# A transformer layer on eight cores: divisor as a ninth column, one far tile summed by TensorE, last exponents straight from the scores, and expert and feed-forward outputs in token layout

## The chip, the cores and the metric

The kernel runs on the 8 cores of one Trainium2 chip. Each core computes 256 of the 2048 tokens and exchanges nothing with the others. The metric is the device time of the slowest core in microseconds (us). The engines are PE (TensorE), DVE (VectorE), ACT (ScalarE), POOL (GpSimd) and SP, which here only issues transfers. Each engine runs its instructions in the order of the program; semaphores hold one engine back until another has got far enough.

## The reference

Attention and a mixture of experts both read the normalised input, and their outputs are added to it. Cut to what matters:

```python
xn = layernorm(x)                                   # 2048 tokens, 128 channels
# attention block on xn: 16 heads of 8 channels
scores = q . shift(k, d) * scale + pos_bias         # d = 0..32 (near), 48 64 96 128 192 (far)
alpha = softmax(scores over the 38 offsets)
flat = sum(alpha * shift(v, d));  gate = sigmoid(h @ gate_w + gate_b)
x1 = xn + (flat * gate) @ out_w + out_b
attn = x1 + gelu(layernorm2(x1) @ fc1_w + fc1_b) @ fc2_w + fc2_b
# experts on xn: 8 of them, each token's best 2 are weighted by the softmax w
up, g = the two halves of xn @ gate_up[e] + bias, clipped at 7
moe = sum over e of w[e] * (((up + 1) * g * sigmoid(1.702 g)) @ down[e] + down_bias[e])
out = x + attn + moe
```

## The kernel before, in words

A core holds its 256 tokens as two tiles of 128 (`OWN_TILES`) and 256 tokens ahead of them as a halo. The program is one straight list per engine, written out by hand; there is no planner.

**Near attention.** Eight blocks of 32 queries, two to a PSUM bank, so four banks `b` (`SC_BANKS`). For each bank DVE takes the negated maximum of the scores (`near_max`, L554), adds it to the scores while moving them out of PSUM (`near_shift`, L559), ACT takes the exponent in place (`near_weights`, L405), DVE transposes 32x32 blocks (`near_transpose`, L565), and PE multiplies by the values (`near_values`, L870). The value operand `vbd` holds for every group of four heads 32 columns of values and four columns of ones, which give the sum of the exponents (the divisor).

**Far attention.** The keys and values of the five far offsets lie in `kvf`, shifted by transfers. POOL multiplies queries by keys, one token tile at a time (`far_scores`, L297); DVE sums over the 8 channels (L624), takes the maximum (L630), joins it with the near maximum (L635) and writes the shifted scores to `expo` (L636, L638). ACT takes one exponent over all of it (L448). Then tile 1 goes to DVE (product L642, sum over the five offsets L662) and tile 0 to POOL (product L303, three additions L307 to L309 into `ofar`). DVE scales the near part (L651, L654), adds near and far divisors (L646, L659), divides (L665, L672).

**The rest.** PE transposes the attention output (L907), DVE multiplies by the gate (`mix_t`, L690), PE applies `out_w` in token layout (L915) and once more in channel layout into the common sum (L918). For each expert PE computes two halves (L829), ACT evacuates them (L410, L416), DVE clips `up` (`clip`, L570; the first two by POOL, L333) and multiplies (`times_gate`, L580), POOL multiplies by the token's expert weight (`times_weight`, L315, tile `act_w`) and PE adds the expert up in bank `B_ACC` (L842). After the attention output, DVE computes the second layernorm (L698 to L714), PE the feed-forward layer (L932, L941), DVE adds everything up (L725, L730) and two transfers store the output. All of this output part has the channels on the partitions and the 256 tokens along the row.

The list of DVE around the second layernorm is `x1` (L698), statistics (L702, L705), `clip(5)`, `clip(6)`, reciprocal (L710), `times_gate(5)`, the two normalised tiles `z2` (L714). POOL at that time runs its eight `times_weight`.

Of the kernel before, what the change touches and what calls it, by code (L numbers as in the profile page):

```python
# [5 lines left out]
CORES = 8  # L6
# [7 lines left out]
BLOCK = 32  # L14
# [5 lines left out]
VB = BLOCK + J  # L20
# [38 lines left out]
N_L = C_OBR + D  # L59


def build(nc, x_own, x_halo, xt, first_consts, w_first, w_gate, late_consts, router, gate_up, down, down_bias, fc1, fc2, out_w, out, w_rows):
# [3 lines left out]
    with ExitStack() as ctx:  # L66
# [9 lines left out]
        xt_sb = sb("xt_sb", [128, OWN])  # L76
# [17 lines left out]
        out_bias = sb("out_bias", [128, 1])  # L94
# [18 lines left out]
        base = sb("base", [128, OWN])  # L113
# [19 lines left out]
        lfar = sb("lfar", [128, OWN_TILES, HEADS])  # L133
        lsum = sb("lsum", [128, OWN_TILES, HEADS])
        linv = sb("linv", [128, OWN_TILES, HEADS])
        ofar = sb("ofar", [128, OWN_TILES, D])
# [21 lines left out]
        y_t = sb("y_t", [128, OWN])  # L158
# [3 lines left out]
        def bank(b, c0=0, c1=512):  # L162
# [10 lines left out]
        O_NEAR = bank(B_O, 0, OWN_TILES * HG * VB).rearrange("p (t n) -> p t n", t=OWN_TILES)  # L173
        N_TOK = bank(B_NTOK, 0, OWN_TILES * HEADS).rearrange("p (t n) -> p t n", t=OWN_TILES)

        names = ("xo_in xh_in wa_in wg_in cl_in warm_done opened band_done kbd_dve kbd_act ca_in wr_in gu_in0 gu_in1 down_in db_in fc1_in fc2_in outw_in xt_in stored "
# [4 lines left out]
                 "far_pv ofar0_done ofar1_done o_sum linv_done lnear_done lfar_done lsum_done o_ps o_done o_tr mix_done attn_ps x1_read stats2 sd2_done rs2_done z2_done z2_tr h2_a "  # L181
                 "h2_b fc1_ps hid_done fc2_ps outs_ps sum_done y_done w_tr wt_done w_stored wrep_in0 wrep_in1 gu_ps u_done th_done "
                 "u_clip u_clip_pool gu_act act_done base_done xnb_done").split()
        S = {n: sem(n) for n in names}

        with nc.Block() as block:

            @block.sync
            def _(sp):
# [8 lines left out]
                sp.dma_start(xt_sb[:], xt).then_inc(S["xt_in"], 16)  # L198
# [28 lines left out]
                sp.dma_start(out[:, 128:], y_t[:, 128:]).then_inc(S["stored"], 16)  # L227
# [3 lines left out]
            def _(pool):  # L231
# [27 lines left out]
                P.tensor_tensor(out_bias[:], cb[:, C_OB:C_OB + 1], cb[:, C_F2B:C_F2B + 1], ALU.add)  # L259
                P.tensor_scalar(up_bias[:], gub[:, 1, :], 1.0, None, ALU.add).then_inc(S["consts_done"], 1)  # L260
                link(P.memset(vbd[:], 0.0))
                for j in range(J):
                    last = P.memset(vbd[32 * j:32 * j + 32, :, :, BLOCK + j], 1.0)
                    if j < J - 1:
                        link(last)
# [17 lines left out]
                pool.wait_ge(S["xt_in"], 16)  # L283
                pool.wait_ge(S["xnt_done"], 1)
                P.tensor_tensor(base[:], xt_sb[:], xn_t[:], ALU.add).then_inc(S["base_done"], 1)
# [15 lines left out]
                def far_values(t):  # L301
                    pool.wait_ge(S["expo_done"], 1)
                    link(P.tensor_tensor(heads_prod[:, t],  # L303
                                    expo[:, t, 0:NFAR, :].unsqueeze(3).to_broadcast([128, NFAR, HEADS, HD]),
                                    kvf[:, 4 * t + 2:4 * t + 2 + NFAR, 1, :].rearrange("p f (h d) -> p f h d", d=HD), ALU.mult))
                    terms = heads_prod[:, t]
                    link(P.tensor_tensor(terms[:, 0:2], terms[:, 0:2], terms[:, 2:4], ALU.add))  # L307
                    link(P.tensor_tensor(terms[:, 0], terms[:, 0], terms[:, 1], ALU.add))
                    P.tensor_tensor(ofar[:, t, :].rearrange("p (h d) -> p h d", d=HD), terms[:, 0], terms[:, 4], ALU.add  # L309
                                    ).then_inc(S["ofar0_done"], 1)  # L310
# [25 lines left out]
                far_values(0)  # L336
                for e in range(EXPERTS):
                    times_weight(e)
# [67 lines left out]

# [64 lines left out]
            def _(dve):  # L471
# [195 lines left out]
                def far_add(t):  # L667

                    V.tensor_tensor(o[:, t, :], o[:, t, :], ofar[:, t, :], ALU.add).then_inc(S["o_sum"], 1)
# [356 lines left out]
```

## Time and profile before

| | |
|---|---|
| median of 3 runs (range) | 46.06 us (45.98 to 48.19) |
| profiled execution: its own time | 46.14 us |
| its span on the slowest core (core 4) | 44.4 us; the eight cores 43.6 to 44.4 |
| busy: PE, DVE, ACT, POOL | 36.0 (81%), 32.9 (74%), 27.2 (61%), 25.7 (58%) us |
| granted clock of PE in the 40 slices | 9 tenths or more in each |
| chain that ended last, by engine | DVE 50%, PE 20%, issue 9%, DMA 8%, POOL 4%, ACT 3% |

The profiled execution took 46.14 us, of which 44.4 lie between the first and the last instruction of core 4. Busy shares say how full an engine is, not that it sets the end; that is read from the chain of waits, which is followed back from the last instruction. "issue" is time in which nothing shown was waited for. Where two instructions of an engine overlap a little in a timeline, the next one began before the first had wholly ended.

### The profile page before, as it was taken

To read this page: it belongs to the slowest core of one execution; us is meant where nothing else is said; L and a number is where in the kernel's file an instruction comes from. 1 tells how busy PE (TensorE), PEld (TensorE's weight loads), DVE (VectorE), ACT (ScalarE), POOL (GpSimd) and SP (SyncE) were. 2 spreads that over 40 slices of the span, in tenths; PEclk is the share of its full clock that TensorE was granted. 3 is DMA by queue.
4 is the path that set the end of the run, shared out by engine and by line. 5 is a ranking of instruction groups with operands and counts; after the bars stand their busy time and mean duration, and the time that the engine had idled before them with its cause. 6 is when DMAs were issued, how large, how long until landed. Compare 5 with 4: busy or idle time off the path is not lost.

```text
span 44.4 us, 1033 instructions; the slowest of 8 cores (43.6 to 44.4 us)
## 1 busy us (share of the span) xinstructions
PE 36.0 (81%) x360; PEld 25.1 (57%) x360; DVE 32.9 (74%) x92; ACT 27.2 (61%) x59; POOL 25.7 (58%) x46
## 2 busy tenths in 40 slices
PE   0999749999997899779999956949988928999800
PEld 0331135698885869378699626617944224889700
DVE  2000995979969899999999799999999998304310
ACT  0930218979859697972960799995892864690000
POOL 5700058987006799999999299816799266510000
PEclk9999999999999999999999999999999999999999
DMA  0299797699806988968710788841000000000021
GB/s 0 66 268 214 225 239 148 155 182 267 360 30 143 269 237 208 78 89 304 254 46 17 288 270 259 163 144 52 15 0 0 7 0 0 15 0 0 0 65 54
DMA packets 3622, 5.69 MB, mean 128 GB/s; under 512 B 528, under 2 KB 2592, under 8 KB 3616
## 3 DMA queue, kind: packets, MB, share of 16 engines
q1 hardware_dynamic: 3328, 5.42, 47.5%
q10 hardware_dynamic: 288, 0.20, 1.8%
q8 instruction: 3, 0.05, 0.7%
q14 instruction: 3, 0.02, 0.2%
HBM read 4.55 MB, written 0.14 MB: 106 GB/s over the span
## 4 chain that ended last, share of the span: by engine, by line
DVE 50%; PE 20%; issue 9%; DMA 8%; POOL 4%; ACT 3%; POOLq 0%; DVEq 0%
DMA xo<-in_x_own 8%; PE ps L932 4%; DVE prob_t L565 4%; PE ps L941 4%; DVE sfar L624 4%; DVE th L580 3%; PE ps L842 3%; DVE nmax L554 3%; DVE ofar L662 3%; DVE kvf L543 2%; DVE kbd L537 2%; PE ps L752 2%; DVE z L714 2%; PE ps L829 2%; DVE prod L642 2%
## 5 line engine op out<-in xcount | busy, mean ns | idle before, releaser
L829 PE MATMUL ps<-xn_t,gu 128*128 128x256 f32 x32 | 8.1, 391 | 0.8 <-ACT th L410 0.8
L315 POOL TENSOR_TENSOR act_w<-th,w_rep 128x256 f32<-128x256 f32 x8 | 6.2, 786 | 3.7 <-DVE th L580 3.7
L829 PEld LDWEIGHTS ps<-xn_t,gu 128*128 128x128 f32 x32 | 5.7, 189 | 1.9 <-issue 1.2
L739 PE MATMUL ps<-warm 128*128 128x512 bf16 x12 | 4.7, 533 | 1.2 <-DVE warm L483 1.2
L842 PE MATMUL ps<-act_w,down_sb 128*128 128x256 f32 x16 | 4.7, 399 | 0.3 <-POOL act_w L315 0.2
L795 PE MATMUL ps<-kbd,qm 128*128 128x256 f32 x16 | 3.9, 388 | 0.4 <-ACT ps L360 0.4
L416 ACT ACTIVATE up<-ps,up_bias 128x256 f32<-128x256 f32 x8 | 3.8, 486 | 0.7 <-PE ps L829 0.7
L580 DVE SCALAR_TENSOR_TENSOR th<-th,up 128x256 f32<-128x256 f32 x8 | 4.1, 545 | 0.1
L410 ACT ACTIVATE th<-ps,wa 128x256 f32<-128x256 f32 x8 | 3.7, 494 | 0.0
L842 PEld LDWEIGHTS ps<-act_w,down_sb 128*128 128x128 f32 x16 | 2.7, 189 | 1.7 <-POOL act_w L315 1.5
L405 ACT ACTIVATE prob<-prob 128x512 f32<-128x512 f32 x4 | 2.5, 631 | 1.8 <-DVE prob L559 1.7
L739 PEld LDWEIGHTS ps<-warm 128*128 128x128 bf16 x12 | 1.4, 128 | 3.7 <-issue 1.6
L795 PEld LDWEIGHTS ps<-kbd,qm 128*128 128x128 f32 x16 | 2.9, 189 | 1.0 <-ACT qm L389 0.6
L297 POOL TENSOR_TENSOR prod<-q_tok,kvf 128x640 f32<-128x640 f32 x2 | 3.1, 1557 | 0.1
L870 PE MATMUL ps<-vbd,prob_t 128*32 128x36 f32 x128 | 2.5, 200 | 0.6 <-ACT vbd L424 0.6
L870 PEld LDWEIGHTS ps<-vbd,prob_t 128*32 128x32 f32 x128 | 2.2, 112 | 1.3 <-ACT vbd L424 0.9
L495 DVE BATCH_NORM_STATS2 stats<-xo 128x6 f32<-128x128 f32 x2 | 0.5, 284 | 3.3 <-DMA xo<-in_x_own 3.3
L565 DVE STREAM_TRANSPOSE prob_t<-prob 128x512 f32<-128x512 f32 x4 | 2.8, 694 | 0.0
L559 DVE TENSOR_TENSOR prob<-ps,nmax 128x512 f32<-128x512 f32 x4 | 2.7, 673 | 0.0
L554 DVE TENSOR_REDUCE nmax<-ps 128x8 f32<-128x512 f32 x4 | 2.7, 668 | 0.0
L303 POOL TENSOR_TENSOR prod<-expo,kvf 128x640 f32<-128x640 f32 x1 | 1.9, 1865 | 0.9 <-ACT expo L448 0.9
L570 DVE TENSOR_SCALAR up<-up 128x256 f32<-128x256 f32 x6 | 2.4, 405 | 0.0
(138 smaller groups left out, 82.3 us busy)
## 6 DMA issues: line engine op xcount, KB each, us to landing
gu<-in_gate_up SPq DMA_DIRECT2D x2, 512.0 KB, 8.1
w_rep<-w_rows SPq DMA_DIRECT2D x2, 512.0 KB, 5.8
kvf<-kvf SPq DMA_DIRECT2D x3, 192.0 KB, 3.0
down_sb<-in_down SPq DMA_DIRECT2D x1, 512.0 KB, 6.8
fc_sb<-in_fc SPq DMA_DIRECT2D x2, 256.0 KB, 6.8
ca<-in_first_consts SPq DMA_DIRECT2D x1, 256.0 KB, 5.0
wa<-in_w_first SPq DMA_DIRECT2D x1, 211.0 KB, 4.3
cl<-in_late_consts SPq DMA_DIRECT2D x1, 196.0 KB, 6.1
```

Of the source, the lines that this page charges most:

```text
L297: P.tensor_tensor(heads_prod[:, t], q_tok[:, t, :].rearrange("p (h d) -> p h d", d=HD).unsqueeze(1).to_broadcast([128, NFAR, HEADS, HD]), ...
L315: P.tensor_tensor(act_w[:, e, :], th[:, e, :], w_rep[:, e, :], ALU.mult).then_inc(S["act_done"], 1)
L410: A.activation(th[:, e, :], bank(B_GU[e % len(B_GU)], 0, OWN), ACT.Gelu_apprx_sigmoid, bias=col(C_GU + 2 * e)).then_inc(S["th_done"], 1)
L416: A.activation(up[:, e, :], bank(B_GU[e % len(B_GU)], OWN, 2 * OWN), ACT.Identity, bias=up_bias[:, e:e + 1]).then_inc(S["u_done"], 1)
L554: V.tensor_reduce(nmax[:, SC_BLOCKS * b:SC_BLOCKS * b + SC_BLOCKS, :], sc[b], AX.X, ALU.max, negate=True).then_inc(S["near_max"], 1)
L565: V.transpose(prob_t[:, SC_BLOCKS * b:SC_BLOCKS * b + SC_BLOCKS].rearrange("p s g w -> p (s g w)"), prob[:, b, :]).then_inc(S["probt_done" ...
L580: V.scalar_tensor_tensor(out=th[:, e, :], in0=th[:, e, :], scalar=TOP, in1=up[:, e, :], op0=ALU.min, op1=ALU.mult).then_inc(S["gu_act"], 1)
L739: last = E.matmul(bank(b), warm[:, 0:128], warm[:], start=True, stop=True, skip_group_check=True)
L795: last = E.matmul(sc[b][:, i].rearrange("p g w -> p (g w)"), qm[:, s].rearrange("p j r -> p (j r)"), kbd[:, :, BLOCK * s:BLOCK * s + WINDO ...
L829: last = E.matmul(bank(B_GU[e % len(B_GU)], OWN * half, OWN * half + OWN), gu[:, e, INNER * half:INNER * half + INNER], xn_t[:], start=Tru ...
L842: return E.matmul(bank(B_ACC, 0, OWN), down_sb[:, e, :], act_w[:, e, :], start=False, stop=(e == EXPERTS - 1), skip_group_check=True)
L870: last = E.matmul(O_NEAR[32 * g:32 * g + 32, t, VB * hg:VB * hg + VB], prob_t[:, s, hg, BLOCK * half:BLOCK * half + BLOCK], vbd[:, s + hal ...
```

## The change

1. **Ninth column.** `vbd` has its columns ordered head by head, eight values and a one, so that numerator and divisor of a head stand beside each other. DVE scales all 288 columns in one operation, and the far products carry the exponent itself as ninth element: ACT writes the far exponents into `prod[..., HD]`. The separate divisor sums (L646, L651, L659) go.
2. **One far tile by TensorE.** Tile 0's five products are added up by PE with an identity as the stationary operand (`far_sum`, bank `B_NTOK`) instead of by POOL. DVE makes three of the five products and POOL two. Tile 1 stays on DVE, now with nine columns. The exponent is two instructions.
3. **Last exponents straight from the scores.** For bank 3, `near_shift` goes; ACT takes the exponent of the scores in PSUM with the negated maximum as its bias, eight instructions of 64 columns (`last_weights`). The copy of the router weights `w_t` now comes ahead of it, `up_out(0)` behind.
4. **Token layout.** `experts_out` and the last feed-forward product swap their operands, and each expert takes two products of 128 columns. The residual sum is `rest` = x1 + x + fc2 bias (POOL, between `times_weight(4)` and `times_weight(5)`), so the second use of `out_w` (L918), the load of the transposed input `xt` and the tile `base` go. The late constants get 128 columns more (`xf` reads them).

```diff
-VB = BLOCK + J
+HN = HD + 1
+VB = J * HN
...
-                sp.dma_start(xt_sb[:], xt).then_inc(S["xt_in"], 16)
...
-                P.tensor_tensor(out_bias[:], cb[:, C_OB:C_OB + 1], cb[:, C_F2B:C_F2B + 1], ALU.add)
...
-                P.tensor_tensor(base[:], xt_sb[:], xn_t[:], ALU.add).then_inc(S["base_done"], 1)
+                P.tensor_tensor(xf[:], xo[:, 0:OWN_TILES * D].rearrange("p (t n) -> p t n", t=OWN_TILES),
+                                cl[:, C_F2R:C_F2R + D].unsqueeze(1).to_broadcast([128, OWN_TILES, D]), ALU.add
+                                ).then_inc(S["xf_done"], 1)
...
-                def far_values(t):
-                    pool.wait_ge(S["expo_done"], 1)
-                    link(P.tensor_tensor(heads_prod[:, t],
...
+                def far_values():
+                    pool.wait_ge(S["far_exp"], 1)
+                    P.tensor_tensor(heads_prod[:, 0, 3:5],
+                                    prod[:, 0, 3:5, :, HD].unsqueeze(3).to_broadcast([128, 2, HEADS, HD]),
+                                    kvf[:, 5:7, 1, :].rearrange("p f (h d) -> p f h d", d=HD), ALU.mult
+                                    ).then_inc(S["far_pv_pool"], 1)
...
-                far_values(0)
-                for e in range(EXPERTS):
+                far_values()
+                for e in range(5):
+                    times_weight(e)
+                pool.wait_ge(S["xf_done"], 1)
+                pool.wait_ge(S["x1_read"], 1)
+                P.tensor_tensor(rest[:], x1[:], xf[:], ALU.add).then_inc(S["rest_done"], 1)
+                for e in range(5, EXPERTS):
                     times_weight(e)
...
+                def last_weights():
+                    b = SC_BANKS - 1
+                    act.wait_ge(S["near_max"], b + 1)
+                    for i in range(SC_BLOCKS):
+                        for g in range(HG):
+                            c0 = WINDOW * (HG * i + g)
+                            k = SC_BLOCKS * b + i
+                            last = A.activation(prob[:, b, c0:c0 + WINDOW], sc[b][:, i, g, :], ACT.Exp,
+                                                bias=nmax[:, k, g:g + 1])
+                    last.then_inc(S["near_exp"], 1)
...
-                A.activation(expo[:], expo[:], ACT.Exp).then_inc(S["expo_done"], 1)
+                A.activation(prod[:, :, :, :, HD], expo[:, :, 0:NFAR, :], ACT.Exp).then_inc(S["far_exp"], 1)
+                A.activation(expo[:, :, NFAR, :], expo[:, :, NFAR, :], ACT.Exp).then_inc(S["expo_done"], 1)
...
                 near_max(3)
-                near_shift(3)
                 near_transpose(2)
...
+                far_values(0, 3)
+                far_values(1, NFAR)
                 dve.wait_ge(S["expo_done"], 1)
...
+                V.tensor_tensor(o_sum[:], O_NEAR.rearrange("p t (h n) -> p t h n", n=HN),
+                                expo[:, :, NFAR, :].unsqueeze(3).to_broadcast([128, OWN_TILES, HEADS, HN]), ALU.mult
+                                ).then_inc(S["near_part"], 1)
+                dve.wait_ge(S["far_pv"], 2)
+                V.tensor_reduce(ofar[:], prod[:, 1].rearrange("p f h n -> p h n f"), AX.X, ALU.add).then_inc(S["ofar_done"], 1)
+                dve.wait_ge(S["near_part"], 1)
+                dve.wait_ge(S["far_sum_ps"], 1)
+                V.tensor_tensor(o_sum[:, 0], o_sum[:, 0], FAR_SUM.rearrange("p (h n) -> p h n", n=HN), ALU.add
+                                ).then_inc(S["o_add"], 1)
+                dve.wait_ge(S["ofar_done"], 1)
+                V.tensor_tensor(o_sum[:, 1], o_sum[:, 1], ofar[:], ALU.add).then_inc(S["o_add"], 1)
+                clip(3)
+                dve.wait_ge(S["o_add"], 2)
+                V.reciprocal(linv[:], o_sum[:, :, :, HD]).then_inc(S["linv_done"], 1)
...
-                V.scalar_tensor_tensor(out=base[:], in0=bank(B_ACC, 0, OWN), scalar=out_bias[:], in1=base[:], op0=ALU.add,
-                                       op1=ALU.add).then_inc(S["sum_done"], 1)
+                V.tensor_tensor(rest[:], bank(B_ACC, 0, OWN_TILES * D).rearrange("p (t c) -> p t c", c=D), rest[:], ALU.add
+                                ).then_inc(S["sum_done"], 1)
...
                 def experts_out(e):
                     pe.wait_ge(S["act_done"], e + 1)
-                    return E.matmul(bank(B_ACC, 0, OWN), down_sb[:, e, :], act_w[:, e, :], start=False,
-                                    stop=(e == EXPERTS - 1), skip_group_check=True)
+                    for t in range(OWN_TILES):
+                        last = E.matmul(bank(B_ACC, D * t, D * t + D), act_w[:, e, 128 * t:128 * t + 128], down_sb[:, e, :],
+                                 start=False, stop=False, skip_group_check=True)
+                    return last
+
+                def far_sum():
+
+                    pe.wait_ge(S["expo_sh"], 1)
+                    pe.wait_ge(S["far_pv"], 1)
+                    pe.wait_ge(S["far_pv_pool"], 1)
+                    for f in range(NFAR):
+                        last = E.matmul(FAR_SUM, ident, prod[:, 0, f].rearrange("p h n -> p (h n)"), start=(f == 0),
+                                        stop=(f == NFAR - 1), skip_group_check=True)
+                    last.then_inc(S["far_sum_ps"], 1)
...
                 open_sum()
+                far_sum()
                 experts_in(5)
...
-                E.matmul(bank(B_ACC, 0, OWN), outw[:], mix_t[:], start=False, stop=False, skip_group_check=True)
...
-                        last = E.matmul(bank(B_FC2[t], 0, 128), fc2_sb[:, f, :], hid[:, f, 128 * t:128 * t + 128],
+                        last = E.matmul(bank(B_FC2[t], 0, D), hid[:, f, 128 * t:128 * t + 128], fc2_sb[:, f, :],
```

The order of DVE from the last bank's maximum to the division, before (the names are tiles; `ps` is PSUM):

```order
L554 TENSOR_REDUCE nmax<-ps 128x8
L559 TENSOR_TENSOR prob<-ps,nmax 128x512
L565 STREAM_TRANSPOSE prob_t<-prob 128x512
L624 TENSOR_REDUCE sfar<-prod 128x80
L565 STREAM_TRANSPOSE prob_t<-prob 128x512
L624 TENSOR_REDUCE sfar<-prod 128x80
...
L642 TENSOR_TENSOR prod<-expo,kvf 128x80x8
L646 TENSOR_REDUCE lfar<-expo 128x32
L651 TENSOR_TENSOR lsum<-ps,expo 128x32
L654 TENSOR_TENSOR o<-ps,expo 128x128 x2
L659 TENSOR_TENSOR lsum<-lsum,lfar 128x32
L662 TENSOR_REDUCE ofar<-prod 128x128
```

and with the change:

```order
L565 TENSOR_REDUCE nmax<-ps 128x8
L576 STREAM_TRANSPOSE prob_t<-prob 128x512
L634 TENSOR_REDUCE sfar<-prod 128x80
L576 STREAM_TRANSPOSE prob_t<-prob 128x512
L634 TENSOR_REDUCE sfar<-prod 128x80
...
L653 TENSOR_TENSOR prod<-prod,kvf 128x48x8
L653 TENSOR_TENSOR prod<-prod,kvf 128x80x8
L662 TENSOR_TENSOR o_sum<-ps,expo 128x288
L666 TENSOR_REDUCE ofar<-prod 128x144
L669 TENSOR_TENSOR o_sum<-o_sum,ps 128x144
```

The fourth shift has left the list, so the last transpose, still behind the first far sum, waits for ACT alone; the products are two instead of one, and the divisor operations are gone. On POOL the second half of the list was

```order
L333 TENSOR_SCALAR up<-up 128x256 x2
L303 TENSOR_TENSOR prod<-expo,kvf 128x80x8
L307 TENSOR_TENSOR prod<-prod 128x32x8
L308 TENSOR_TENSOR prod<-prod 128x16x8
L309 TENSOR_TENSOR ofar<-prod 128x128
L315 TENSOR_TENSOR act_w<-th,w_rep 128x256 x8
```

and is now

```order
L328 TENSOR_SCALAR up<-up 128x256 x2
L302 TENSOR_TENSOR prod<-prod,kvf 128x32x8
L310 TENSOR_TENSOR act_w<-th,w_rep 128x256 x5
L336 TENSOR_TENSOR rest<-x,xf 128x256
L310 TENSOR_TENSOR act_w<-th,w_rep 128x256 x3
```

Four operations on the far values became one smaller one, and an addition of 256 columns stands between the fifth and the sixth expert.

## Rows read from the trace of the kernel before

**Rows 1.** Chain of waits, core 4: start us, length us, what.
```profile
12.13 0.09 DVE logit L586
...
24.69 0.37 ACT expo L448
...
29.61 0.30 DVE o L672
...
39.36 0.86 PE ps L842 x4
40.22 1.80 PE ps L941 x16
```
**Rows 2.** DVE's timeline: start us, length us, line, operation, out<-in, shapes, count.
```profile
19.34 0.65 DVE L554 TENSOR_REDUCE nmax<-ps 128x8 f32<-128x512 f32 x1
...
22.04 0.70 DVE L565 STREAM_TRANSPOSE prob_t<-prob 128x512 f32<-128x512 f32 x1
22.66 0.86 DVE L624 TENSOR_REDUCE sfar<-prod 128x80 f32<-128x720 f32 x1
```
**Rows 3.** ACT by line and shape: count | busy us, mean ns | idle.
```profile
L416 ACT ACTIVATE up<-ps,up_bias 128x256 f32<-128x256 f32 x8 | 3.8, 486 | 0.7 <-PE ps L829 0.7
L405 ACT ACTIVATE prob<-prob 128x512 f32<-128x512 f32 x4 | 2.5, 631 | 1.8 <-DVE prob L559 1.7
L389 ACT ACTIVATE qm<-ps,q_bias,q_scale 128x128 f32<-128x128 f32 x4 | 1.6, 451 | 0.0
L448 ACT ACTIVATE expo<-expo 128x192 f32<-128x192 f32 x1 | 0.4, 362 | 1.8 <-DVE expo L638 1.8
```
**Rows 4.** ACT's timeline, three masked copies one behind the other.
```profile
12.78 1.15 ACT L389 ACTIVATE qm<-ps,q_bias,q_scale 128x128 f32<-128x128 f32 x3
```
**Rows 5.** POOL's timeline, the second tile of far scores.
```profile
20.47 1.55 POOL L297 TENSOR_TENSOR prod<-q_tok,kvf 128x640 f32<-128x640 f32 x1
```
**Rows 6.** Timeline of DVE and POOL, where far products begin.
```profile
25.09 0.82 DVE L642 TENSOR_TENSOR prod<-expo,kvf 128x640 f32<-128x640 f32 x1 [0.22 <-ACT expo L448]
25.20 1.86 POOL L303 TENSOR_TENSOR prod<-expo,kvf 128x640 f32<-128x640 f32 x1 [0.88 <-ACT expo L448]
```
**Rows 7.** Timeline of DVE and POOL, two expert products and a weighting.
```profile
32.09 0.41 DVE L580 SCALAR_TENSOR_TENSOR th<-th,up 128x256 f32<-128x256 f32 x1
32.25 0.84 POOL L315 TENSOR_TENSOR act_w<-th,w_rep 128x256 f32<-128x256 f32 x1 [0.36 <-DVE th L580]
32.43 0.94 DVE L580 SCALAR_TENSOR_TENSOR th<-th,up 128x256 f32<-128x256 f32 x1
```
**Rows 8.** DVE by line and shape.
```profile
L662 DVE TENSOR_REDUCE ofar<-prod 128x128 f32<-128x640 f32 x1 | 1.3, 1256 | 0.0
L730 DVE TENSOR_TENSOR y_t<-ps,base 128x128 f32<-128x128 f32 x2 | 0.6, 291 | 0.9 <-PE ps L941 0.9
L654 DVE TENSOR_TENSOR o<-ps,expo 128x128 f32<-128x128 f32 x2 | 0.5, 276 | 0.0
L665 DVE RECIPROCAL linv<-lsum 128x32 f32<-128x32 f32 x1 | 0.3, 333 | 0.0
```
**Rows 9.** PE's timeline, the opening of the common sum.
```profile
25.46 0.69 PE L838 MATMUL ps<-w_t,db 8*128 8x256 f32 x2
```
**Rows 10.** Timeline of DVE and POOL around the second layernorm.
```profile
33.29 0.41 DVE L698 TENSOR_TENSOR x<-ps,xn_b 128x256 f32<-128x256 f32 x1
...
33.92 0.72 POOL L315 TENSOR_TENSOR act_w<-th,w_rep 128x256 f32<-128x256 f32 x1
...
34.43 0.36 DVE L570 TENSOR_SCALAR up<-up 128x256 f32<-128x256 f32 x1
34.71 0.28 DVE L570 TENSOR_SCALAR up<-up 128x256 f32<-128x256 f32 x1
```
**Rows 11.** Late constants: SP's timeline, issue start and length.
```profile
3.06 0.43 SPq L196 DMA_DIRECT2D cl<-in_late_consts  x1
```
**Rows 12.** DMA issues: count, KB, us from issue to landing.
```profile
cl<-in_late_consts SPq DMA_DIRECT2D x1, 196.0 KB, 6.1
```

More of the change, by code:

```diff
@@ L58, with build @@
 C_OBR = C_FAR + OWN_TILES * NFAR * HEADS
-N_L = C_OBR + D
-def build(nc, x_own, x_halo, xt, first_consts, w_first, w_gate, late_consts, router, gate_up, down, down_bias, fc1, fc2, out_w, out, w_rows):
+C_F2R = C_OBR + D
+N_L = C_F2R + D
+def build(nc, x_own, x_halo, first_consts, w_first, w_gate, late_consts, router, gate_up, down, down_bias, fc1, fc2, out_w, out, w_rows):
     fp32 = mybir.dt.float32
@@ L112, in build @@
         xn_t = sb("xn_t", [128, OWN])
-        base = sb("base", [128, OWN])
+        xf = sb("xf", [128, OWN_TILES, D])
+        rest = sb("rest", [128, OWN_TILES, D])
         kbd = sb("kbd", [128, HG, BLOCK + OWN])
@@ L226, in _ @@
                 sp.wait_ge(S["y_done"], 2)
-                sp.dma_start(out[:, 128:], y_t[:, 128:]).then_inc(S["stored"], 16)
+                sp.dma_start(out[128:, :], y_t[:, 1, :]).then_inc(S["stored"], 16)
                 sp.wait_ge(S["stored"], 16 * 2)
@@ L262, in _ @@
                 for j in range(J):
-                    last = P.memset(vbd[32 * j:32 * j + 32, :, :, BLOCK + j], 1.0)
+                    last = P.memset(vbd[32 * j:32 * j + 32, :, :, HN * j + HD], 1.0)
                     if j < J - 1:
@@ L423, in head_values_out @@
                     for j in range(J):
-                        A.copy(vbd[32 * j:32 * j + 32, :, :, HD * j:HD * j + HD],
+                        A.copy(vbd[32 * j:32 * j + 32, :, :, HN * j:HN * j + HD],
                                V_HEADS[32 * j:32 * j + 32].rearrange("p b (g d) -> p b g d", g=HG)).then_inc(S["v_done"], 1)
@@ L467, in _ @@
                 act.wait_ge(S["y_done"], 1)
-                A.dma_start(out[:, 0:128], y_t[:, 0:128]).then_inc(S["stored"], 16)
+                A.dma_start(out[0:128, :], y_t[:, 0, :]).then_inc(S["stored"], 16)
             @block.vector
@@ L673, in divide @@
+                dve.wait_ge(S["linv_done"], 1)
+                for t in (1, 0):
+                    V.tensor_tensor(o[:, t, :].rearrange("p (h d) -> p h d", d=HD), o_sum[:, t, :, 0:HD],
                                     linv[:, t, :].unsqueeze(2).to_broadcast([128, HEADS, HD]), ALU.mult
                                     ).then_inc(S["o_done"], 1)
-                dve.wait_ge(S["ofar1_done"], 1)
-                far_add(1)
-                clip(3)
-                dve.wait_ge(S["linv_done"], 1)
@@ L729, in _ @@
                     dve.wait_ge(S["fc2_ps"], t + 1)
-                    V.tensor_tensor(y_t[:, 128 * t:128 * t + 128], bank(B_FC2[t], 0, 128), base[:, 128 * t:128 * t + 128],
-                                    ALU.add).then_inc(S["y_done"], 1)
+                    V.tensor_tensor(y_t[:, t, :], bank(B_FC2[t], 0, D), rest[:, t, :], ALU.add
+                                    ).then_inc(S["y_done"], 1)
             @block.tensor
@@ L994, in late_consts @@
         return np.concatenate([sel, before, rows(a["L0_ffn_router_bias"]),
-                               (far if core else far_start).reshape(128, -1), rows(a["L0_attn_out_b"])], axis=1)
+                               (far if core else far_start).reshape(128, -1), rows(a["L0_attn_out_b"]), rows(a["L0_attn_fc2_b"])], axis=1)
     shared = {
@@ L1024 @@
     r = run_bass_kernel_spmd(nc, in_maps, core_ids=list(range(CORES)))
-    return np.concatenate([r.results[c]["y"].T for c in range(CORES)]).reshape(1, TOKENS, D)
+    return np.concatenate([r.results[c]["y"] for c in range(CORES)]).reshape(1, TOKENS, D)
```

81 lines of the change are left out of this document (24 added, 57 removed).

## The prediction, made before the result was known

> **What bounds the kernel now.** I read the span and the chain of waits first, then the timelines of the engines on the chain, and the tables by line and shape for durations. In the chain [rows 1] the reader is to see that from the near scores to the second layernorm the path runs down DVE's list, with one visit to ACT, the far exponent at 24.69, and that the last piece is PE: the two last experts (0.86 us) and the feed-forward product (1.80 us). So a change in the middle is worth what it takes out of DVE's list, provided that DVE doesn't wait for something else instead. The granted clock is full throughout, so PE's terms need no second price.
>
> I sum against the profiled execution, 46.14 us (a span of 44.4 and 1.74 around it); the median of the runs shown is 46.06, 0.08 lower. A change under 2%, 0.92 us, is what I call no change: about what a measurement of this kernel can tell.
>
> **Term 1, the last exponents: -0.07.** DVE loses a shift of 512 columns. What matters is when the last transpose can start, since the second far sum stands right behind it: the two start 0.62 us apart [rows 2]. Today they start at 22.04 and 22.66. In the change the transpose waits for ACT's eight exponents, and these wait for the maximum, which ends at 19.34 + 0.65 = 19.99 [rows 2].
>
> - One exponent: with a bias per partition an ACT instruction of 256 columns takes 0.486 us; between 192 and 512 columns a column costs (0.631 - 0.362) / 320 = 0.84 ns [rows 3]. For 64 columns that is 0.486 - 192 x 0.84 ns = 0.325 us.
> - Eight of them: three of 0.451 us take 1.15 together [rows 3, 4], so the step is 0.35 and they overlap by 0.10. The step here is 0.225, and eight take 7 x 0.225 + 0.325 = 1.90 us.
> - From 20.03 they end at 21.93; the transpose starts at about 21.97 and the second far sum at 22.59, 0.07 earlier than today.
>
> So nearly all of the removed shift turns into a wait of DVE for ACT. Both ends: with no overlap at all, eight take 2.60, the sum starts at 23.29, and the term is +0.63; on the other side the sum can't start before POOL's second product, which ends at 20.47 + 1.55 = 22.02 [rows 5], so the term is at least -0.56 with 0.08 for the handing over. I take the overlap of [rows 4], the nearest row with a bias per partition.
>
> The Trainium skill (ScalarE: Activation LUTs, What ACT_TABLE_LOAD costs) gives an ACTIVATE with a pointer bias as about 280 ns + 0.833 ns per column, overlapping by about 93 ns. By it eight take an estimated 7 x 0.240 + 0.333 = 2.01 us and this term is +0.04 instead of -0.07; the masked copies here overlap by 0.10, which agrees.
>
> **Term 2, from the far exponent to the divided output: +0.12.** Today it runs from 24.69 to 29.61 + 0.30 = 29.91 [rows 1], 5.22 us. I count the new list from the exponent's start.
>
> - The exponent over 160 instead of 192 columns: 0.362 - 32 x 0.84 ns = 0.335 [rows 3]. DVE's first product starts 0.04 later, at 0.37 (today 25.09 - 24.69 = 0.40 after 0.362).
> - DVE's product of 384 columns: 640 take 0.82 [rows 6], 128 take 0.276 [rows 8], so a column costs 1.06 ns and 384 take 0.55. It ends at 0.92.
> - POOL starts its 256 columns 0.11 behind DVE, as today [rows 6]. [rows 7] show what two such instructions do to each other: POOL's weighting, begun at 32.25, ended at 33.09, 0.59 after DVE's first product (32.50); DVE's second, begun at 32.43, ended only at 33.37, 0.28 after POOL, and took 0.94 instead of 0.41. They pass in turns, and the second DVE product lets POOL go first. So POOL ends at 0.92 + 0.59 = 1.51.
> - DVE's second product, 640 columns, needs 0.82 less the 0.13 that the blocked one saved (0.41 - 0.28): it ends at 2.20. This is the wait that the change adds in the middle, about 0.54.
> - Scaling 288 columns: 0.276 + 160 x 1.06 ns = 0.45; neighbours overlap by 0.08 [rows 2], so 2.12 to 2.57.
> - The sum over five offsets: 640 columns take 1.256 [rows 8], 720 take 1.41: 2.49 to 3.90. The divisors' five columns per head come in here.
> - Two additions of 144 columns, 0.31 each by the 0.291 for 128 [rows 8]: 3.82 to 4.13 and 4.05 to 4.36. The clip, 0.28 [rows 10], to 4.56; the reciprocal, 0.333 [rows 8], from 4.48 to 4.81; the divisions, 0.30 each [rows 1] and a step of 0.21, from 4.83 to 5.34. That is 0.12 more than 5.22.
>
> PE's sum of tile 0 stays beside this. PE is free at 25.46 + 0.69 = 26.15 [rows 9], 1.46 in this count, and has POOL's product at 1.56. Sixteen passes of 128 columns take 1.80 [rows 1], so the ten of 144 take 1.27, and it is ready by about 3.0, before the first addition at 3.82. Behind it on PE are two experts, eight passes of 256 columns, 1.72 by [rows 1]; they end at about 4.7, before the first division ends at 5.12, so the transposes that wait there lose nothing. If that cover of 0.4 went, each excess would land on the path less the two expert products that DVE does meanwhile.
>
> Bounds: if the two engines didn't block each other, the list would be 0.54 shorter, -0.42. If POOL had to let both DVE products pass, it would end at 2.25, PE at about 3.7, and the first addition would still start near 3.8. Upward, a strided exponent or more turns of POOL: +0.4.
>
> **Term 3, the residual addition on POOL: +0.54.** `rest` waits for `x1`, which ends at 33.29 + 0.41 = 33.70 [rows 10], while POOL is in its fourth weighting; the fifth runs from 33.92 to 34.64. So the addition comes up at 34.64, exactly where DVE has `clip(5)` and `clip(6)`, and both stand before the reciprocal and `z2`. [rows 10] show that a clip waits as well: the one begun at 34.43 ended 0.15 after POOL's weighting, and took 0.36; the next, alone, ended at 34.99 after 0.28. Taking turns, `clip(5)` ends at 34.79, POOL's 256 columns end 0.59 later [rows 7], at 35.38, and `clip(6)` 0.15 after them, at 35.53 instead of 34.99. `times_gate(5)`, the sixth weighting and `z2` follow in the same order as now, so 0.54 is carried on to the second layernorm and all that hangs on it. Bounds: 0 if the addition finds a gap, 0.9 if it blocks a second DVE instruction as well.
>
> **Term 4, token layout on PE: +0.04.** The last two experts are eight passes of 128 columns instead of four of 256: 8 x 1.80 / 16 = 0.90 against 0.86 [rows 1]. The feed-forward product has as many passes of the same shape as before.
>
> **At nothing:** the dropped L918, since PE waits for POOL's weightings right behind it; without that it would gain its two passes, 0.43 by the 0.86. The dropped first loads and the longer constants: these are issued at 3.06 and land 6.1 later [rows 11, 12], at 9.2; a third more bytes add at most 2.0, 11.2, and DVE reads them at 12.13 [rows 1]; without that cover the excess would be the cost. `xf` takes the place of `base` with the same shape. The copy of the router weights comes earlier, into ACT's wait. DVE's final addition and the stores keep their size.
>
> **Sum:** -0.07 + 0.12 + 0.54 + 0.04 = +0.63, 46.77, say **46.8 us**: a little slower, within 2%.
>
> **The rivals.**
>
> - *Only one of the two blockings happens.* If the middle runs free, the sum is -0.07 - 0.42 + 0.54 + 0.04 = +0.09, **46.2**. For it: POOL's far product may be ready a little later and find both DVE products done. Against it: [rows 7]. Chance 0.22.
> - *Faster than before: neither blocks.* -0.07 - 0.42 + 0 + 0.04 = -0.45, **45.7**. For it: the addition on POOL falls into a gap if the fifth weighting ends 0.35 later or `clip(6)` comes first. Against it: in [rows 7, 10] each waiting engine got its turn. Chance 0.17.
> - *ACT decides.* The eight small exponents read PSUM, each waits for the one before, and don't overlap: +0.63 + 0.12 + 0.54 + 0.04 = +1.33, **47.5**. The point from which it loses anything is a step of 0.235 (22.66 - 0.62 - 0.04 - 20.03 = 1.97 for all eight); the forecast has 0.225. Against it: all neighbouring ACT rows overlap. Chance 0.13.
> - *Something not seen,* chance 0.08, and my forecast as it stands, 0.40.
>
> The range 45.5 to 47.3 holds the forecast with its bounds, both cases without a blocking, and leaves out most of ACT's case and the far ends. Faster by over 2% (below 45.14) needs no blocking and a term 1 near its lower end, or a gain that I don't see: 0.12. Slower by over 2% (above 46.98) is ACT's case and the upper side of the forecast's own terms, since 46.8 lies close under the line: 0.28. Within 2%: 0.60.
>
> **What would show it.** Term 1: DVE idle for about 0.5 us before the last transpose, put down to ACT, and the second far sum starting about where it does now. Term 2: the 640-column product taking 1.3 us instead of 0.82, with POOL's product inside it. Term 3: `clip(6)` taking 0.7 to 0.8 beside `rest`. Term 4: the chain's end unchanged in its pieces. The prediction is wrong in term 2 if that product takes 0.8, in term 3 if `rest` starts before 34.4 or after `z2`, and as a whole if DVE waits for PE's sum.

## The result, and the profile after

The changed kernel takes 49.11 us, the median of 4 runs (48.29 to 51.68), beside 46.11 us for the kernel before in the same session (45.98 to 48.19). The ratio is 1.047, with a 95% interval of 1.031 to 1.064: **slower**, and outside the forecast range. The ratio leaves out executions in which one die was over 1% slower than the other or the time was over 1.5% above the kernel's fastest, so it stands for about 46.11 x 1.047 = 48.3 us rather than for the median. The profiled execution took 48.29 us.

The top of its page, with the span, the busy times, and the granted clock in 40 slices of the span (9 is full):

```profile
span 46.5 us, 1086 instructions; the slowest of 8 cores (44.1 to 46.5 us)
PE 38.7 (83%) x386; PEld 29.0 (62%) x386; DVE 33.0 (71%) x88; ACT 28.5 (61%) x67; POOL 23.6 (51%) x43
PEclk9999999999999999999999999999999955599999
```

Three slices near the end show 5 where before there were only 9s. The same execution core by core:

```profile
core 0: 45.8 us, clock 0.963
core 1: 46.4 us, clock 0.963
core 2: 46.4 us, clock 0.963
core 3: 44.6 us, clock 1.000
core 4: 44.1 us, clock 1.000
core 5: 45.9 us, clock 0.963
core 6: 44.4 us, clock 1.000
core 7: 46.5 us, clock 0.963
```

There are two kinds of core, and no die is all of one kind. Those at full clock took 44.1 to 44.6 us, where the cores of before took 43.6 to 44.4; those at 0.963 took 45.8 to 46.5. The end of the chain of waits on core 7 (start, us, what) shows where:

```profile
34.79 0.34 DVE up L581 x2
35.14 0.60 issue
36.13 1.01 DVE z L709 x2
37.18 0.58 PE ps L935 x2
37.76 0.85 PE ps L842 x4
38.62 2.88 PE ps L943 x8
41.50 0.89 PE ps L842 x8
42.40 1.80 PE ps L952 x16
44.22 0.29 DVE y_t L725
```

Eight passes of L842 take 0.89 us at 41.50, but four take 0.85 at 37.76: the same instruction at half speed. The same holds for the first feed-forward product, L943, with 2.88. The last product L952 takes 1.80, as in [rows 1]. PE's own list, on core 7 and on core 4, whose clock stayed full (the bracket is the idle time ahead, and who ended it):

```profile
37.18 0.58 PE L935 MATMUL ps<-xo,z 128*128 128x128 f32 x2 [1.49 <-DVE z L709]
38.41 3.09 PE L943 MATMUL ps<-h_t,fc_sb 128*128 128x256 f32 x8
```

```profile
36.10 0.44 PE L935 MATMUL ps<-xo,z 128*128 128x128 f32 x2 [1.49 <-DVE z L709]
37.13 1.96 PE L943 MATMUL ps<-h_t,fc_sb 128*128 128x256 f32 x8
```

Both cores idle for 1.49 us ahead of the second layernorm's transposes, and one pays for it while the other does not: 3.09 against 1.96 us for L943. In the kernel before (core 4) the same stretch is 0.97 us long, PE's longest after the start of the program, and the product behind it runs at full speed:

```profile
36.36 0.44 PE L924 MATMUL ps<-xo,z 128*128 128x128 f32 x2 [0.97 <-DVE z L714]
37.40 1.97 PE L932 MATMUL ps<-h_t,fc_sb 128*128 128x256 f32 x8 [0.16 <-issue]
```

The stretches of core 7 (from:to, length, busy us of PE, weight load, DVE, ACT and POOL, then the granted clock) date the fall:

```profile
30.00:37.00 7.00, 5.01 (x30) 3.89 (x30) 6.93 (x19) 4.76 (x10) 5.42 (x7) 1.00 0.01 3
37.00:38.00 1.00, 0.82 (x5) 0.82 (x6) 0.87 (x4) 0.20 (x1) 0.51 (x2) 0.67 0.00 0
38.00:39.00 1.00, 1.00 (x5) 0.90 (x5) 0.84 (x2) 0.26 (x1) 0.27 (x1) 0.50 0.03 8
41.00:44.00 3.00, 3.00 (x27) 2.94 (x25) 0.71 (x2) 0.91 (x2) 0.00 (x0) 1.00 0.00 0
```

The clock was full until 37, while PE worked 5.01 of 7 us; it fell to 0.50, the lower of its levels of 1.2 and 2.4 GHz, just behind the idle stretch, when PE was busy again, and was full once more from 41.

The predicted signs are there too. DVE's list on core 4, term 1:

```profile
18.42 0.65 DVE L565 TENSOR_REDUCE nmax<-ps 128x8 f32<-128x512 f32 x1
20.93 0.71 DVE L576 STREAM_TRANSPOSE prob_t<-prob 128x512 f32<-128x512 f32 x1 [0.46 <-ACT prob L414]
21.62 0.90 DVE L634 TENSOR_REDUCE sfar<-prod 128x80 f32<-128x720 f32 x1
```

DVE waits 0.46 us for ACT, and the far sum starts 21.62 - 18.42 = 3.20 us after the maximum did; before it was 3.32 [rows 2]. Terms 2 and 3 in the engines' lists of core 7:

```profile
24.78 0.49 ACT L458 ACTIVATE prod<-expo 128x160 f32<-128x160 f32 x1 [1.94 <-DVE expo L648]
25.30 1.77 DVE L653 TENSOR_TENSOR prod<-prod,kvf 128x384 f32<-128x384 f32 x2 [0.35 <-ACT prod L458]
25.42 0.97 POOL L302 TENSOR_TENSOR prod<-prod,kvf 128x256 f32<-128x256 f32 x1 [0.94 <-ACT prod L458]
26.54 1.46 PE L852 MATMUL ps<-prod,xo 128*128 128x144 f32 x10 [0.36 <-POOL prod L302]
34.71 1.10 DVE L581 TENSOR_SCALAR up<-up 128x256 f32<-128x256 f32 x2
34.89 0.77 POOL L336 TENSOR_TENSOR rest<-x,xf 128x256 f32<-128x256 f32 x1
```

Both engines' products overlap from 25.42 on, and DVE's two take 1.77 together. PE's ten passes of the far sum end at 28.00, before DVE wants them at 28.68, so nobody waits there. The two clips take 1.10 us, with `rest` inside them, where they took 0.56 before (34.43 to 34.99, [rows 10]).

The way to the end of the span, core 7 after against core 4 before, both the slowest of their execution; the numbers of before are those of the forecast's working and of [rows 1, 2, 10], and the starts and ends of after are in the lines above or in the same lists:

| stretch of the way | before | after | difference | forecast |
|---|---|---|---|---|
| start to last maximum | 19.34 | 19.30 | -0.04 | 0 |
| last maximum to second far sum (term 1) | 3.32 | 3.40 | +0.08 | -0.07 |
| second far sum to far exponent | 2.03 | 2.08 | +0.05 | 0 |
| far exponent to divided output (term 2) | 5.22 | 5.40 | +0.18 | +0.12 |
| divided output to `x1` | 3.38 | 3.40 | +0.02 | 0 |
| `x1` to normalised tiles `z2` (term 3) | 3.02 | 3.55 | +0.53 | +0.54 |
| `z2` to the last addition (term 4) | 6.03 | 7.38 | **+1.35** | +0.04 |
| sum | 42.34 | 44.51 | +2.17 | +0.63 |

Of the +2.17, 0.82 arose before the end of `z2`, where the forecast had 0.59, and 1.35 behind it. That second part is the clock but for 0.02 to 0.04: by the two chains, L943 takes 0.91 longer (2.88 instead of 1.97), the four passes of L842 0.26 (0.85, instead of 0.43 and a gap of 0.16), the transposes ahead of them 0.14 (0.58 instead of 0.44).

### The profile page after: what moved, and what is told of

Its sections match the earlier page's. It is cut to its first block, busy times and chain, and to the rows that moved or that the text cites. A ratio compares the mean times of both kernels' runs of the same rounds, so it can differ in the third digit from the quotient of the medians.

```text
span 46.5 us, 1086 instructions; the slowest of 8 cores (44.1 to 46.5 us)
## 1 busy us (share of the span) xinstructions
PE 38.7 (83%) x386; PEld 29.0 (62%) x386; DVE 33.0 (71%) x88; ACT 28.5 (61%) x67; POOL 23.6 (51%) x43
## 4 chain that ended last, share of the span: by engine, by line
DVE 37%; PE 24%; ACT 13%; issue 9%; DMA 8%; POOL 4%; POOLq 0%; DVEq 0%
DMA xo<-in_x_own 8%; PE ps L943 6%; PE ps L952 4%; PE ps L842 4%; ACT vbd L435 4%; ACT prob L414 3%; DVE th L591 3%; DVE prod L653 3%; DVE kvf L554 2%; ACT prob L405 2%; DVE kbd L548 2%; DVE z L709 2%; PE ps L747 2%; DVE sfar L634 2%; PE ps L826 2%
## 5 line engine op out<-in xcount | busy, mean ns | idle before, releaser
L734 PE MATMUL ps<-warm 128*128 128x512 bf16 x12 | 5.2, 589 | 1.2 <-DVE warm L494 1.2
L842 PE MATMUL ps<-down_sb,act_w 128*128 128x128 f32 x32 | 5.3, 304 | 0.6 <-POOL act_w L310 0.6
L842 PEld LDWEIGHTS ps<-down_sb,act_w 128*128 128x128 f32 x32 | 4.6, 209 | 1.2 <-POOL act_w L310 1.2
L943 PE MATMUL ps<-h_t,fc_sb 128*128 128x256 f32 x8 | 3.1, 557 | 0.0
L476 ACT ACTIVATE hid<-ps,wa 128x256 f32<-128x256 f32 x4 | 1.9, 476 | 1.9 <-PE ps L943 1.9
```

The costliest lines, as they stand in the source:

```text
L734: last = E.matmul(bank(b), warm[:, 0:128], warm[:], start=True, stop=True, skip_group_check=True)
L842: last = E.matmul(bank(B_ACC, D * t, D * t + D), act_w[:, e, 128 * t:128 * t + 128], down_sb[:, e, :], start=False, stop=False, skip_group ...
L943: E.matmul(bank(B_FC1[f], 0, OWN), fc1_sb[:, 128 * f:128 * f + 128], h2_t[:], start=True, stop=True).then_inc(S["fc1_ps"], 1)
```

## The experiments

The terms were in place; the question was what made the clock fall, on some cores only. Three theories:

- **G, the gap:** term 3 lengthens PE's idle stretch ahead of the second layernorm's transposes from 0.97 to 1.49 us, and that lets the clock fall. Nothing in the new products is needed for it.
- **W, less work:** without L918 PE has less to do in the stretch before.
- **S, the shape:** the token layout's passes of 128 columns load PE differently.

The counts of cores below full clock in all timed executions tell the theories apart better than the times, so they stand together here (a core counts when its mean granted clock is under 0.98; the idle stretches are those of the one profiled execution):

| kernel | longest PE idle stretch there (us) | cores below full clock |
|---|---|---|
| before (three sessions) | 0.97 | 10 of 464, 5 of them in one execution (down to 0.853 there) |
| after | 1.49 | 24 of 48 |
| after, `rest` last | 0.96 | 0 of 80 |
| after, zero products in the gap | 0.42 | 0 of 32 |
| before, one addition on POOL | 1.50 | 24 of 48 |
| before, two operations on DVE | 1.51 | 24 of 48 |
| before without L918 | 0.98 | 2 of 80 |
| `rest` last, all far products on DVE | 0.97 | 2 of 96 |
| second layernorm drawn ahead | 0.91, beside 0.60 and 0.66 | 24 of 96 |
| the same with zero products | 0.66 ahead of L923, 0.17 ahead of L942 | 1 of 96 |

### The residual addition moved behind all weightings

```diff
-                for e in range(5):
+                for e in range(EXPERTS):
                     times_weight(e)
 ...
                 P.tensor_tensor(rest[:], x1[:], xf[:], ALU.add).then_inc(S["rest_done"], 1)
-                for e in range(5, EXPERTS):
-                    times_weight(e)
```

> The changed kernel with POOL's residual addition moved behind its eighth weighting. The changed kernel's profile shows PE at half its granted clock in the feed-forward layer on five of eight cores, after PE had stood idle for 1.49 us ahead of the second layernorm's transposes (0.97 us in the kernel before). Theory G (the longer idle stretch, which comes from the residual addition standing among DVE's clips, lets the clock fall): the stretch goes back to about 0.95 us, the clock stays 1.000 on all cores, and the time is my forecast without its third term, 46.2 us. Theory W (the clock falls because PE has less work in that stretch, the second product with out_w being gone): the clock still falls on several cores, and the time is 48.5 less 0.54, about 48.0. Theory S (products of 128 columns with the activations as stationary operand don't hold the clock): as W.

46.41 us; ratio to before 1.0025 (0.999 to 1.006). PE's list on core 3:

```profile
36.66 0.44 PE L933 MATMUL ps<-xo,z 128*128 128x128 f32 x2 [0.96 <-DVE z L707]
37.69 1.97 PE L941 MATMUL ps<-h_t,fc_sb 128*128 128x256 f32 x8
```

The clips are back at 0.56, the idle stretch at 0.96, L941 at 1.97, and all clocks at full. Moving one POOL instruction takes back the whole loss, and all of the token layout is still in this kernel: S falls, and W with it, since L918 is missing here too. From the end of `z2` to the last addition it takes 36.61 to 42.66, 6.05 us, against 6.03 before, so term 4 by itself is +0.02.

### The gap filled, the delay kept

```diff
+                pe.wait_ge(S["u_done"], EXPERTS)
+                pe.wait_ge(S["th_done"], EXPERTS)
+                zeros(5, 1)
                 pe.wait_ge(S["z2_done"], OWN_TILES)
```

`zeros` multiplies a tile of zeros, here five times 512 columns, into a bank that nobody reads any more.

> The changed kernel with five zero products of 512 bf16 columns on PE, in the idle stretch ahead of the second layernorm's transposes (about 1.07 us of 1.49; they write a bank that is free then). Nothing else moves, so DVE and POOL keep the delay of the residual addition. If the clock is all that my forecast missed, the clock stays 1.000 and the time is the forecast, 46.8 us. Theory G and W both say so. Theory S: the feed-forward layer still runs at half clock on some cores, about 48.5. If something else than the clock costs the time, it stays at 48.5 with the clock at 1.000.

47.20 us; ratio 1.018 (1.012 to 1.024). On core 5:

```profile
34.81 1.10 DVE L581 TENSOR_SCALAR up<-up 128x256 f32<-128x256 f32 x2
35.62 1.24 PE L734 MATMUL ps<-warm 128*128 128x512 bf16 x5
38.32 1.97 PE L946 MATMUL ps<-h_t,fc_sb 128*128 128x256 f32 x8
```

The clips still take 1.10 and `z2` is as late as in the changed kernel; only PE is busy in between, and L946 takes 1.97. This is the case that the forecast priced, full clock and all four terms: its 46.77 is 1.014 times its base, inside the interval. So the loss of the change has two parts: about 0.8 us by the terms (0.5 to 1.1 by the interval), and the rest by the clock.

### One addition on POOL in the kernel before

```diff
-                for e in range(EXPERTS):
+                for e in range(5):
+                    times_weight(e)
+                pool.wait_ge(S["xnb_done"], 1)
+                pool.wait_ge(S["x1_read"], 1)
+                P.tensor_tensor(spare[:], x1[:], xn_b[:], ALU.add).then_inc(S["spare_done"], 1)
+                for e in range(5, EXPERTS):
                     times_weight(e)
```

> The kernel before with one more addition of 256 columns on POOL between the fifth and the sixth weighting, into a tile that nobody reads. Theory G: clip(6) is blocked, the second layernorm comes 0.54 us later, PE stands idle for 1.5 us and the clock falls on several cores: 46.1 + 0.54 + 1.4 = about 48.0. Theories W and S: PE's work is that of before, so the clock stays 1.000 and the time is 46.1 + 0.54 = 46.7.

48.19 us; ratio 1.036 (1.029 to 1.043). On core 2:

```profile
34.50 1.10 DVE L576 TENSOR_SCALAR up<-up 128x256 f32<-128x256 f32 x2
34.68 0.77 POOL L342 TENSOR_TENSOR spare<-x,xn_b 128x256 f32<-128x256 f32 x1
36.98 0.44 PE L930 MATMUL ps<-xo,z 128*128 128x128 f32 x2 [1.50 <-DVE z L720]
```

The old kernel, its layout and L918 untouched, loses most of what the whole change lost through one unused addition in this place. Its clock falls as in the changed kernel, on 24 of 48 cores.

### The kernel before without the second use of `out_w`

```diff
                 last.then_inc(S["attn_ps"], 1)
-                E.matmul(bank(B_ACC, 0, OWN), outw[:], mix_t[:], start=False, stop=False, skip_group_check=True)
                 for e in range(5):
```

> The kernel before without the second product with out_w in channel layout, so the attention output is missing from the final sum (the second layernorm still gets it). Theory W: the clock falls on several cores, 47.5 or more. Theories G and S: nothing waits for that product, the time is 46.1 and the clock 1.000.

46.17 us; ratio 1.001 (0.997 to 1.005). W falls: 2 of 80 cores below full clock, as rare as before. It also shows that L918 was worth nothing in time, as the forecast had it.

### The gap made without POOL

The addition on POOL could have done something else than make DVE late. Here DVE does two more operations of 256 columns between `clip(6)` and the reciprocal, and POOL's list is that of before.

```diff
                 clip(6)
+                V.scalar_tensor_tensor(out=spare[:, 0, :], in0=up[:, 2, :], scalar=TOP, in1=up[:, 3, :], op0=ALU.min,
+                                       op1=ALU.mult).then_inc(S["spare_done"], 1)
+                V.tensor_scalar(spare[:, 1, :], up[:, 3, :], 1.0 - LIMIT, 1.0 + LIMIT, ALU.max, ALU.min
+                                ).then_inc(S["spare_done"], 1)
```

> The kernel before with two more operations of 256 columns on DVE between clip(6) and the reciprocal, one product and one clip (0.35 + 0.20 us by the steps of such rows), into a tile that nobody reads. POOL and PE have the work of before. If it is PE's idle stretch that lets the clock fall, whoever makes it longer, the stretch is 1.5 us here too, several cores run the feed-forward layer at half clock, and the time is about 48.2 as with the addition on POOL. If POOL's work itself were needed for it, the clock stays 1.000 and the time is 46.1 + 0.55 = 46.7.

48.21 us; ratio 1.044 (1.036 to 1.051). On core 0:

```profile
34.17 0.57 DVE L571 TENSOR_SCALAR up<-up 128x256 f32<-128x256 f32 x2
36.65 0.44 PE L929 MATMUL ps<-xo,z 128*128 128x128 f32 x2 [1.51 <-DVE z L719]
37.73 3.25 PE L937 MATMUL ps<-h_t,fc_sb 128*128 128x256 f32 x8
```

The clips are undisturbed, the gap is 1.51, and the clock falls again on 24 of 48 cores. Whatever delays `z2` by half a microsecond at this place does it. G stands.

### All far products on DVE

On top of the kernel with `rest` last, POOL makes no far product; DVE makes all ten.

```diff
-                pool.wait_ge(S["sfar_done"], 1)
-                far_values()
 ...
-                far_values(0, 3)
+                far_values(0, NFAR)
                 far_values(1, NFAR)
 ...
-                    pe.wait_ge(S["far_pv_pool"], 1)
```

> The changed kernel with the residual addition last on POOL, as in the run before, and all ten far products on DVE (640 columns for each tile, none on POOL). My second term says that POOL's product gets its turn between the two DVE products and holds the second by about 0.5 us. If so, the second product takes 0.82 us instead of 1.30, the two together about 1.57 instead of 1.77, the output is divided 0.2 us earlier, and the time is 46.4 - 0.2 = 46.2. If the 1.30 has another cause (the nine-column layout), it stays at 1.30, the list gets 0.27 longer, and the time is 46.7.

46.44 us; ratio 1.000 (0.994 to 1.005). DVE's list on core 0:

```profile
25.28 1.56 DVE L649 TENSOR_TENSOR prod<-prod,kvf 128x640 f32<-128x640 f32 x2 [0.35 <-ACT prod L454]
```

1.56 us for 1,280 columns, against 1.77 for 1,024 of them with POOL beside; in the chain the second product alone takes 0.82. So term 2's blocking was real, and sharing this work with POOL cost more than doing it alone. From the far exponent to the divided output it takes 5.18 us on core 0, against 5.39 on core 3 of the kernel with `rest` last; but in the time of the whole, 0.2 us lies within what the intervals of the two kernels leave open.

### The second layernorm drawn ahead

If half a microsecond ahead of `z2` costs its own length, taking it out should gain it. This kernel, built on the run before, puts `times_gate(3)` to `(5)` and `clip(6)` behind `z2`, keeps `clip(4)` and `clip(5)` among the steps that lead to it, lets the feed-forward product come before the last four experts on PE, and adds the expert sum at the end.

```diff
-                clip(4)
                 times_gate(2)
-                times_gate(3)
-                times_gate(4)
                 dve.wait_ge(S["xnb_done"], 1)
 ...
-                clip(5)
-                clip(6)
+                clip(4)
                 dve.wait_ge(S["sd2_done"], 1)
 ...
-                times_gate(5)
+                clip(5)
 ...
-                for e in range(5):
+                for e in range(3):
                     experts_out(e)
```

> The same with the second layernorm drawn ahead on DVE: x1 follows after the third expert product instead of the fifth, the clips and the expert products 3 to 7 go behind it, PE computes the last expert's halves ahead of the attention transposes, the normalised tiles after three experts, and the feed-forward product before the last four experts. By the rows PE's idle stretch ahead of the transposes is under 1 us, so the clock should stay 1.000. DVE and POOL wait for each other less ahead of x1: the normalised tiles come about 2 us earlier, then PE's list sets the end (after the first feed-forward product five experts, 2.4 us, and 1.8 us). I expect 45.3; if the clock falls, 47.

46.86 us; ratio 1.003 (0.997 to 1.010). The gain did not come. `z2` did: from the far exponent to its end it takes 9.61 us on core 6, against 11.60 on core 0 of the run before, 2.0 less. But to the last addition it takes 17.21 against 17.66, and 19.07 on core 4, whose clock fell. In the profiled execution the three cores at full clock or nearly so had spans of 43.2 to 44.8 us, and the five below it 44.9 to 45.5. One core of each kind, core 6 and then core 4:

```profile
33.68 0.44 PE L931 MATMUL ps<-xo,z 128*128 128x128 f32 x2 [0.90 <-DVE z L701]
34.71 1.97 PE L938 MATMUL ps<-h_t,fc_sb 128*128 128x256 f32 x8 [0.59 <-DVE h_t L705]
```

```profile
34.22 0.44 PE L931 MATMUL ps<-xo,z 128*128 128x128 f32 x2 [0.87 <-DVE z L701]
35.26 3.65 PE L938 MATMUL ps<-h_t,fc_sb 128*128 128x256 f32 x8 [0.59 <-DVE h_t L705]
```

No single idle stretch is longer than the 0.97 us that before mostly got away with, but there are three close together (0.66 ahead of L923, then on core 4 0.87 and 0.59), and 24 of 96 cores fell. My reading of G, that it is the length of one stretch alone, was too narrow. The Trainium skill (TensorE: Matmul & The Clock Gate, A second HAM failure mode: psum-queue depth-cycling) describes a kernel in which PE idles briefly but often between groups of products, and whose clock goes back and forth for it. These rows agree as far as they go: three short stretches, and on core 4 one fall of the clock (0.50 from 36 to 38 us) and one return (1.00 from 39).

### The same with zero products in the gaps

```diff
+                pe.wait_ge(S["u_done"], EXPERTS)
+                pe.wait_ge(S["th_done"], EXPERTS)
+                zeros(4, 1)
                 pe.wait_ge(S["z2_done"], OWN_TILES)
 ...
+                zeros(2, 1)
                 pe.wait_ge(S["h2_a"], 1)
```

> The kernel of the run before (second layernorm first) with zero products of 512 bf16 columns on PE in its two idle stretches: four ahead of the second layernorm's transposes (0.9 us idle there) and two ahead of the feed-forward product (0.6 us). In the run before, two cores kept the full clock and spanned 43.2 and 43.5 us, the throttled ones 44.8 to 45.5. If idle time on PE is what lets the clock fall, all cores keep 1.000 and span 43.2 to 44.2, and the time is 45.7, 0.4 under the kernel before. If the fall has another cause, the time stays at 46.3 to 46.9.

46.16 us; ratio 0.996 (0.992 to 0.999). On core 7:

```profile
32.99 1.03 PE L731 MATMUL ps<-warm 128*128 128x512 bf16 x4
34.34 0.59 PE L731 MATMUL ps<-warm 128*128 128x512 bf16 x2
35.10 1.96 PE L942 MATMUL ps<-h_t,fc_sb 128*128 128x256 f32 x8 [0.17 <-issue]
```

The clock holds, 1 of 96 cores below it, so here too it is idle time on PE that lets it fall. This version is 0.4% faster than the kernel before, which is within the 2% called no change. The profiled execution took 45.72 us with spans of 43.0 to 43.9; others had a core at full clock of 44.5, and up to 47.5, and why a core's span varies by that much from one execution to the next was not looked into. So the median gained about 0.2 us (46.16 against 46.34 in its session) where 0.4 was expected.

## Why the prediction was wrong

The step that failed is the sentence "The granted clock is full throughout, so PE's terms need no second price". It was true of the kernel before and was carried over to the changed one without asking what the forecast's own term 3 does to PE. The term was worked out as +0.54 on DVE's list; that PE, which stands waiting for `z2`, would idle for 0.97 + 0.5 us instead of 0.97 (L924 above) follows from it. No row of the kernel before shows that 1.5 us is too long, as no stretch in it is that long; but the sentence was put without a condition. That half microsecond was priced once, as delay, and it was charged a second time: the granted clock fell to 0.50, and behind `z2` it cost +1.35 us instead of +0.04. "Something not seen" held 0.08, and the range ended at 47.3, below even ACT's case of 47.5.

- **Term 1** (-0.07): -0.12 on core 4 (and much the same on five others), but +0.08 on core 7. The transpose began 2.49 to 2.51 us after the maximum did on all eight cores, where the forecast had 2.63: the exponents began 0.1 later than forecast, behind the copy of the router weights, and the eight took 1.68 us instead of 1.90. They overlap by 0.09, as forecast; it is the single exponent that was mis-sized, 0.292 us in the mean instead of 0.325. The Trainium skill (ScalarE: Activation LUTs, What ACT_TABLE_LOAD costs), cited ahead with an estimate of 2.01, is further off.

  On cores 1 and 7 the far sum began 0.30 and 0.18 us after the transpose had ended, idle time that the trace puts down to nothing. It goes with POOL's second product of far scores, which the forecast had as its lower bound: on all eight cores the sum began 2.06 to 2.08 us after that product had, and on these two the product itself came 0.2 to 0.3 us later, as the first one had waited for a transfer of `kvf`. The forecast allowed 0.08 us from the end of that product to the sum; here it was 0.51 to 0.53, and why was not settled (0.11 on cores 1 and 2 of before, where the sum waited for it too). The rival in which ACT decides did not come about.
- **Term 2** (+0.12): +0.18. The blocking was as described: DVE's second product took 1.30 us (forecast 1.28). The exponent was mis-sized: it writes one column in nine of `prod`, and took 0.49 instead of 0.335 us, which put DVE's first product 0.15 late; the second product ended 2.29 us into the count instead of 2.20, and from there on the list ran as forecast, to within 0.04. The Trainium skill (SBUF — State Buffer, SBUF: two separate sides) says that a DVE instruction with two SBUF inputs and a POOL instruction that reads SBUF share a port pair, and that the one which comes second is blocked for the whole of the first; 1.30 against 0.82 [rows 6] agrees. Another row does not: on core 4 the changed kernel's L646 on DVE, 160 columns with two such inputs, took 0.32 us from 23.24 and was not held by POOL's two clips, which ran from 21.34 to 23.55.
- **Term 3** (+0.54): +0.53 ahead of `z2`, by the mechanism told. `rest` ran from 34.89 and stretched the clips; what the delay did to PE was left out.
- **Term 4** (+0.04): +0.02 at full clock (the kernel with `rest` last), +1.35 as it ran.
- **At nothing:** the dropped L918 is shown at nothing (ratio 1.001). The stretches of the table that carry no term, the start with its constants and transfers among them, moved by 0.05 and less.

With PE kept busy in the gap the forecast's sum comes true (1.018, with 1.014 inside the interval); so what the forecast had on DVE, POOL and ACT held in its sum, with two mis-sized exponents and a lower bound that lay too low, and the clock was the hole. That it hits the time of the whole nearly each time follows from the counts: in each of the six executions of the changed kernel 3 to 5 of the 8 cores fell, and the metric is the slowest.

## What to carry to other kernels

When a step delays an operation that PE waits for, price the delay twice: once as delay, and once as idle time of PE ahead of its next products, and look there at how near the old kernel already was to losing its clock. A gap that was all but harmless at 0.97 us (10 of 464 cores below full clock) cost up to 1.3 us more at 1.5, and several shorter ones in a row did it as well. Products of zeros in such a gap are a cheap way to find out, and moving the offending instruction behind the point that PE waits for is better: here it took back all of the loss.

## What the runs showed of the hardware

- The granted clock fell from 1.00 to 0.50 on half of the cores (24 of 48, in each of three kernels) behind an idle stretch of 1.49 to 1.51 us, and its mean over the span was below 0.98 on 10 of 464 cores of before, with 0.97 us in the profiled execution. Five of these ten come from one execution. The fall came when PE was at work again, at 37 to 38 us on core 7, and it was full again from 41.
- Which cores fall changes from execution to execution, on both dies, with the same instructions and the same idle stretch (cores 4 and 7 above, both 1.49). What decides it on a single core was not tried.
- ACT writing every ninth column took 0.49 us for 160 columns, while the 192 contiguous ones of before took 0.362 [rows 3] and 32 contiguous ones in the changed kernel 0.23.
